# Routing with the next image's projection, images written out, the experts in one stage

### What does this kernel compute?

```python
# opens each image: group norm, then inside _L0_conv_ref
xz = gn(x) @ W_in; xh, z = split(xz)
xc = depthwise_conv3x3(xh)
xp = xc @ W_xproj                      # dt_r, B, C
dt = softplus(dt_r @ W_dt + b_dt); dtN = dt @ W_dtN + b_dtN
...                                    # scan over 2304 tokens, three attentions, bit shifts
# closes the program: t = t + _L3_ffn_ref(layernorm(t)), all images together
probs = softmax(xf @ gate_w.T); topk_vals, topk_idx = top_k(probs, 2)
topk_vals = topk_vals / topk_vals.sum(-1)
pos = cumsum(onehot(flat_e)) - 1       # place in the expert's list, in token order
keep = pos < C
buf[flat_e, pos] = xf[token_ids]       # 8 experts
h = gelu(buf @ w1 + b1); expert_out = h @ w2 + b2
out = sum over the two experts of gathered * topk_vals * keep
```

### Which lines change?

- The bodies of the projection and of the routing become functions that return their engines' programs. A new stage runs both: the routing of image b and the projection of image b + 1, in the order shown below for each engine. The first image's projection and the last image's routing stay stages of their own.
- The rows are sent in the same stage as the routing that placed them, not in the next projection.
- Images are written out by Python instead of looped over.
- The projection's lasting tiles and the tiles of the three attentions are taken from one block of SBUF memory.
- The eight experts run in one stage of 48 batches; the weights of expert e + 1 are requested during expert e. One image's t is requested during each of the eight experts, into SBUF, and the combine sums into it there.

```diff
+def l3_route_and_project(nc, A, k, b, m):
+    with ExitStack() as ctx, stage(nc, PROJECT + " " + ROUTE + " sent marked") as (block, z):
+        p = project_programs(nc, A, k, m, z, tiles(nc, ctx, "l0_project_"))
+        r = route_programs(nc, A, k, b, z, tiles(nc, ctx, "l3_route_"))
+        @block.sync
+        def _(sp):
+            r.put(sp)                      # t of image b to HBM
+            sp.wait_ge(z.r_saved, 16)
+            sp.wait_ge(z.r_a_rdy, len(GROUPS))
+            p.load(sp, b + 1)              # x of image b + 1 into the same tile
+            r.gates(sp)
+        @block.tensor
+        def _(pe):
+            r.transposes(pe)
+            p.transposes(pe)
+            r.counts(pe)
+            p.matmuls(pe, counted=z.r_based)
+        @block.scalar
+        def _(act):
+            nc.scalar.preload_act_table_set(LN_EXP)
+            r.activations(act)
+            p.copies(act)
+            p.activations(act)
+        @block.gpsimd
+        def _(pool):
+            p.clear(pool)
+            pool.wait_ge(z.r_a_rdy, len(GROUPS))
+            pool.wait_ge(z.r_routed, 1)
+            send_rows(nc, pool, A, k, z.sent, z.marked)
+        @block.vector
+        def _(dve):
+            link = linker(dve, z.r_link)
+            r.choose(dve, link)            # norm, softmax, the two experts
+            p.groups(dve)                  # group norm of the next image, up to gpad
+            r.place(dve, link)             # counts, places, gates
+            p.main(dve)                    # convolution, softplus, split
...
-def l3_expert(nc, A, k, e):
+def l3_experts(nc, A, k):
...
-    NB = 2 * NX
+    NB = NE * NX
...
+        def weights(sp, e):
+            i = e % 2
+            if e >= 2:
+                sp.wait_ge(z.o_ps, (e - 1) * NX)
+                sp.wait_ge(z.o_sb, (e - 1) * NX)
+                sp.wait_ge(z.h_sb, (e - 1) * NX * NF)
+            sp.dma_start(w1[:, i], A["L3_ffn_w1"][e]).then_inc(w_in[i], 16)
...
+                weights(sp, 0)
+                weights(sp, 1)
+                images = A["t"].shape[0]
+                for q in range(1, NB):
+                    if q >= 3:
+                        sp.wait_ge(z.tr_ps, q - 2)
+                        sp.wait_ge(z.at_rdy, q - 2)
+                    sp.dma_start(x[:, q % 3], rows("buf", q)).then_inc(x_in[q % 3], 16)
+                    if q % NX == 3 and 1 <= q // NX < NE - 1:
+                        weights(sp, q // NX + 1)
+                    if q % NX == 5 and q // NX < images:
+                        sp.dma_start(k.t[:, q // NX], A["t"][q // NX]).then_inc(z.t_in, 16)
+                sp.wait_ge(z.t_in, 16 * images)
...
 def l3_combine(nc, A, k, images, out):
-        x, y, gate = t("x", [P, RING, NT, C]), t("y", [P, RING, NT, 2, C]), t("gate", [P, RING, NT, 2])
+        y, gate = t("y", [P, RING, NT, 2, C]), t("gate", [P, RING, NT, 2])
...
             if b >= RING:
                 engine.wait_ge(z.summed, b - RING + 1)
-                engine.wait_ge(stored[i], 16 * (b // RING))
             engine.dma_start(gate[:, i], A["gate"][b]).then_inc(x_in[i], 16)
-            engine.dma_start(x[:, i], A["t"][b]).then_inc(x_in[i], 16)
...
-                act.dma_start(out[b].rearrange("(j p) c -> p j c", p=P), x[:, i]).then_inc(stored[i], 16)
+                act.dma_start(out[b].rearrange("(j p) c -> p j c", p=P), k.t[:, b]).then_inc(stored[i], 16)
...
-        with nc.Fori(0, images) as b:
-            with ExitStack() as l0:
...
-                l0_project(nc, A, k, b, m)
-                l0_scan(nc, A, k, b, m)
-                l0_finish(nc, k, m)
-            l1_attention(nc, k)
-            l2_attention(nc, A, k)
-            l2_ffn(nc, k)
-            l3_attention(nc, A, k)
-            l3_route(nc, A, k, b)
-        send_last(nc, A, k)
-        with nc.Fori(0, NE // 2) as e:
-            l3_expert(nc, A, k, e)
+        with ExitStack() as work:
+            k.arena = Arena(nc, work, 3 * NH2 * T + 2512 + T)
+            m = l0_tiles(k)
+            l0_project(nc, A, k, 0, m)
+            for b in range(images):
+                image(nc, A, k, b, m)
+                if b + 1 < images:
+                    l3_route_and_project(nc, A, k, b, m)
+            l3_route(nc, A, k, images - 1)
+        k.t = k.sb("t", [P, images, NT, C])
+        l3_experts(nc, A, k)
         l3_combine(nc, A, k, images, out)
```

More of the change, by code:

```diff
@@ L128, in tiles, with __init__, take, tile @@
 def tiles(nc, ctx, prefix=""):
-    return lambda name, shape, dt=F32: ctx.enter_context(nc.sbuf_tensor(prefix + name, shape, dt))
+    return lambda name, shape, dt=F32: ctx.enter_context(nc.sbuf_tensor(f"{prefix}{name}_{next(SERIAL)}", shape, dt))
+class Arena:
+    def __init__(self, nc, ctx, words):
+        self.nc, self.words, self.at = nc, words, 0
+        self.memory = tiles(nc, ctx)("work", [P, words])
+    def take(self, shape, dt):
+        n, size = 1, 2 if dt in (BF16, F16) else 4
+        for d in shape[1:]:
+            n *= d
+        words = -(-n * size // 64) * 16
+        if self.at + words > self.words:
+            return None
+        ap = self.memory[0:shape[0], self.at:self.at + words]
+        self.at += words
+        ap = (ap if dt == F32 else ap.bitcast(dt))[:, 0:n]
+        names = "abcd"[:len(shape) - 1]
+        return ap if len(shape) == 2 else ap.rearrange("p (" + " ".join(names) + ") -> p " + " ".join(names), **dict(zip(names, shape[1:])))
+    def tiles(self, ctx, prefix=""):
+        self.at = 0
+        own = tiles(self.nc, ctx, prefix)
+        def tile(name, shape, dt=F32):
+            ap = self.take(shape, dt)
+            return own(name, shape, dt) if ap is None else ap
+        return tile
 def linker(engine, sem):
@@ L357, in copy_groups @@
             nc.scalar.activation(d, s, ACT.Identity, bias=bias, scale=scale).then_inc(sb, 1)
-def l0_project(nc, A, k, b, m):
[L368 to L382, removed]
+PROJECT = ("x_in tr_ps tr_sb link gn_ps ve lnv rstd g main_ps main_sb xp_ps xp_sb dt_ps "
+           "dt_abs a_link dt_ln relu dt_rdy dtn_ps split clear conv c_link db_link db_rdy")
@@ new lines, with project_programs, load, transposes @@
+ROUTE = ("r_link r_ve r_lnv r_rstd r_a_rdy r_tr_ps r_tr_sb r_lg_ps "
+         "r_exp_in r_exp_out r_m_rdy r_cnt r_routed r_based r_saved")
+Project = namedtuple("Project", "load transposes matmuls copies activations clear groups main")
+Route = namedtuple("Route", "put gates transposes counts activations choose place")
+def project_programs(nc, A, k, m, z, t):
+    bank = k.bank
+    RING = 3
+    xT = t("xT", [P, T])
+    st, mv, sm = t("gn_st", [P, len(GROUPS), 6]), t("gn_mv", [P, 2]), t("gn_sm", [P, 8])
+    xp = t("xp", [SPLIT_ROWS, RING, CH])
+    bc = t("bc", [DS, RING, 2, CH])
+    hpad = t("hpad", [P, SIDE + 2, SIDE + 2])
+    res = t("res", [SPLIT_ROWS, 2, CH])
+    ab, rl = t("ab", [P, NH2, CH]), t("rl", [P, NH2, CH])
+    span = [(r * SIDE, n * SIDE) for r, n in CHUNKS]
+    NC = len(CHUNKS)
+    def load(sp, b):
+        x = A["x"][bass.ds(b, 1)].rearrange("a (j p) c -> p (a j) c", p=P)
+        for p in range(0, P, P // 2):
+            sp.dma_start(k.X[p:p + P // 2], x[p:p + P // 2]).then_inc(z.x_in, 16)
+    def transposes(pe):
+        pe.wait_ge(z.x_in, 32)
+        transpose_tiles(nc, pe, k, k.X, z.tr_ps, z.tr_sb)
+    def matmuls(pe, counted=None):
+        pe.wait_ge(z.link, 2)
+        nc.tensor.matmul(bank[:, 4, 0:1], k.cst("gn"), mv[:, 0:1], start=True, stop=True).then_inc(z.gn_ps, 1)
+        pe.wait_ge(z.link, 5)
+        nc.tensor.matmul(bank[:, 5, 0:1], k.cst("gn"), sm[:, 2:3], start=True, stop=True).then_inc(z.gn_ps, 1)
+        pe.wait_ge(z.g, 1)
+        def ring(j):
+            if j >= 4:
+                pe.wait_ge(z.main_sb, j - 3)
+        def grid(c, dy, dx):
+            r, n = CHUNKS[c]
+            return m.gpad[:, r + dy:r + dy + n, dx:dx + SIDE]
+        for c in range(NC):
+            ring(c)
+            nc.tensor.matmul(bank[:, c % 4, 0:span[c][1]], k.w_h1[:], grid(c, 1, 1), start=True, stop=True).then_inc(z.main_ps, 1)
+        for c in range(NC + 2):
+            if c < NC:
+                n, j = span[c][1], NC + c
+                ring(j)
+                for tap in range(9):
+                    ins = nc.tensor.matmul(bank[:, j % 4, 0:n], k.w_tap[:, tap, :], grid(c, tap // 3, tap % 3),
+                                           start=tap == 0, stop=tap == 8)
+                ins.then_inc(z.main_ps, 1)
+            if 1 <= c <= NC:
+                q, (t0, n) = c - 1, span[c - 1]
+                pe.wait_ge(z.main_sb, NC + q + 1)
+                pe.wait_ge(z.conv, q + 1)
+                if q:
+                    pe.wait_ge(z.xp_sb, q)
+                for h in range(NH2):
+                    ins = nc.tensor.matmul(bank[0:SPLIT_ROWS, 4, 0:n], k.w_xp[:, h, :], m.xc[:, h, t0:t0 + n],
+                                           start=h == 0, stop=h == NH2 - 1)
+                ins.then_inc(z.xp_ps, 1)
+                pe.wait_ge(z.xp_sb, q + 1)
```

(165 more changed lines are left out.)

347 lines of the change are left out of this document (124 added, 223 removed).

### Where does the old version spend its time?

The page is one execution under the profiler, slowest core; times in us unless marked ns, Lnnn a source line. Parts: engine busy times, 40 slices in busy tenths (PEclk is TensorE's granted clock), DMA queues, the critical chain, the costliest instruction groups (busy, mean ns, idle before and its releaser), DMA issues. The chain is left out here.

```text
span 9932.1 us, 119201 instructions
## 1 busy us (share of the span) xinstructions
PE 7573.5 (76%) x42302; PEld 3659.1 (37%) x42302; DVE 6666.4 (67%) x12455; ACT 4574.4 (46%) x7374; POOL 2943.2 (30%) x2091
## 2 busy tenths in 40 slices
PE   5787778797787967877786977879678777869574
PEld 2352235422353223523354223532235232532353
DVE  5867686585956777576866858667775868668213
ACT  3543544354543635435544545436454355435321
POOL 4700164002801056001730028010560027300332
PEclk9987899888997989978998889879899789988897
DMA  2010000100010000100001000100001000010125
GB/s 90 1 49 1 12 19 1 49 1 20 10 31 19 1 30 1 50 1 15 15 1 49 1 26 1 44 7 1 24 1 49 1 12 10 1 49 1 31 59 185
DMA packets 144629, 240.38 MB, mean 24 GB/s; under 512 B 38379, under 2 KB 109974, under 8 KB 137464
## 3 DMA queue, kind: packets, MB, share of 16 engines
q1 hardware_dynamic: 108944, 199.01, 7.1%
q0 software_dynamic: 16512, 24.07, 0.8%
q10 hardware_dynamic: 18560, 9.44, 0.3%
HBM read 136.31 MB, written 122.79 MB: 26 GB/s over the span
## 5 line engine op out<-in xcount | busy, mean ns | idle before, releaser
L1735 DVE TENSOR_REDUCE l_attention_mx<-bank 128x1 f32<-128x512 f32 (+3 forms) x2880 | 1746.7, 657 | 489.5 <-PE bank L1585 245.8
L1678 ACT ACTIVATE l_attention_pr<-bank 128x1024 f32<-128x1024 f32 (+3 forms) x1856 | 1402.6, 798 | 902.6 <-PE bank L1599 894.9
L720 POOL TENSOR_TENSOR l_scan_hc<-l_scan_state,l_scan_cbc 128x960 f32<-128x960 f32 (+1 forms) x640 | 1357.0, 2136 | 141.0 <-DVE l_scan_state L697 133.5
L628 PE MATMUL bank<-l_scan_hc,cf 128*128 128x480 f32 (+1 forms) x2560 | 1137.4, 564 | 16.5 <-POOL l_scan_hc L720 16.5
L1582 PE MATMUL bank<-l_attention_K,l_attention_Q 48*128 48x512 f16 (+3 forms) x3200 | 1077.9, 400 | 86.4 <-DVE l_attention_mx L1735 64.7
L697 DVE TENSOR_TENSOR_SCAN l_scan_state<-bank,l_scan_end,l_scan_u 128x480 f32<-128x480 f32 (+1 forms) x1024 | 1119.2, 1145 | 7.1 <-ACT bank L665 7.1
L1701 POOL TENSOR_SCALAR_AFFINE_SELECT l_attention_pr<-l_attention_pr 128x256 f32<-128x256 f32 x576 | 232.9, 408 | 2581.5 <-ACT l_attention_pr L1678 2577.0
L1599 PE MATMUL bank<-l_attention_Q,l_attention_K 51*128 51x512 f16 (+3 forms) x3712 | 784.0, 344 | 63.4 <-DMA l_attention_Q<-l_attention_rows 35.8
L1613 PE MATMUL bank<-l_attention_pr,l_attention_V 128*32 128x512 f32 (+3 forms) x7424 | 814.6, 513 | 0.0
L644 ACT ACTIVATE l_scan_cbc<-bank 128x480 f32<-128x480 f32 (+1 forms) x640 | 354.7, 554 | 816.6 <-POOL l_scan_hc L720 624.8
L958 PEld LDWEIGHTS bank<-l_attention_V,l_attention_pr 128*128 128x128 f32 x5184 | 691.9, 194 | 54.8 <-ACT l_attention_pr L996 3.2
(11 more groups left out here) (355 smaller groups left out, 12337.9 us busy)
## 6 DMA issues: line engine op xcount, KB each, us to landing
dram_parts<-l_attention_hl SPq DMA_DIRECT2D x64, 576.0 KB, 10.8
l_attention_Q<-dram_parts SPq DMA_DIRECT2D x48, 576.0 KB, 7.3
l_attention_K<-dram_parts SPq DMA_DIRECT2D x48, 576.0 KB, 7.9
dram_y<-dram_zero SPq DMA_DIRECT2D x16, 1152.0 KB, 8.0
l_combine_y<-dram_y SPq DMA_DIRECT2D x8, 2304.0 KB, 17.0
dram_buf<-A SPq DMA_DIRECT2D x10, 1188.0 KB, 13.9
l_expert_xe<-dram_buf SPq DMA_DIRECT2D x48, 247.5 KB, 3.1
X<-in_x SPq DMA_DIRECT2D x16, 576.0 KB, 8.3
```

Source lines behind the costliest of these rows:

```text
L628: ins = nc.tensor.matmul(o, k.cst("ident"), hc[:, q % LAG, h, 0:w], start=False, stop=n == DS - 1)
L720: nc.gpsimd.tensor_tensor(hc[:, s % LAG, :, 0:w], state[:, s % LONG, :, 0:w], mid(cbc[:, s % RING, 0:w], NH2), ALU.mult).then_inc(z.hc_rdy, 1)
L1678: nc.scalar.activation(pr[:, at:at + 2, c0:c0 + w], bank[:, 2 * (e % 2):2 * (e % 2) + 2, c0:c0 + w], ACT.Exp).then_inc(z.p_rdy, 1)
L1735: nc.vector.tensor_reduce(mx[:, units[u][0], h0:h0 + 2 * nh - 1:2, j, m0 // GN], bank[:, first_bank((what, x)), 0:nh * n * P].rearrange("p ...
```

### How fast was the old version?

| what | value |
|---|---|
| time of the profiled execution | 9933.83 us |
| span in its trace | 9932.1 us |
| mean granted TensorE clock | 0.878 |
| busy in the span: PE, DVE, ACT, POOL | 76%, 67%, 46%, 30% |
| instructions of all engines | 119201 |
| instruction fetches, two queues | 5.67 and 2.19 MB |
| first pass of the loop: first memset (L495) to gates (L1870) | 46.8 to 1210.7 us |
| last pass, the same | 8146.1 to 9283.7 us |
| window 9290 to 9345 (last send): PE busy, POOL busy | 0.00 and 35.95 us |
| window 9480 to 9610 (experts): PE busy, DMA share | 100.35 us, 0.21 |
| window 9850 to 9932 (combine): DVE busy, DMA share, rate | 66.84 us (252 instructions), 0.99, 364 GB/s |
| combine: first DMA issued | 9829.11 us |
| first expert stage: first load issued; the second's | 9346.49; 9466.96 us |

### What did the forecast say?

No engine was taken to be at its limit at the three places changed; the stages there are chains with an idle TensorE. Savings 132 + 58 + 11 + 3 = 204 us; predicted 9765 us, range 9725 to 9812.

### Faster or slower?

The kernel now needs 1.7% less time.

The changed kernel takes 9796.35 us (median of 4, 9789.5 to 9798.69) against 9963.46 us before (4 runs, 9936.14 to 9966.43). The ratio is 0.9832, with a 95% interval of 0.9820 to 0.9844: 167 us less. In a second comparison the ratio was 0.9825 (0.9809 to 0.9841). The two traced executions differ by less, 9932.1 against 9787.8 us, because the one of the kernel before was one of its quickest: 9933.83 us, where its medians in the three comparisons are 9948 to 9963.

The account below looks back on a forecast made before the run.

Parts of the forecast that it names:

- The seam: Between images, seven times: x requested once the old image is normalised, saving 18.8 us each, 132 us in all.
- The experts: Expert stages: run in one stage, TensorE's 21.5 us gaps at three changes of expert give 58 us.
- The combine: Final combine: t loaded during the experts, VectorE's sums become the limit, 92 instead of 103 us, 11 us saved.
- The merged last send: Tail, after the last routing: dropping the separate stage around the last send gives 3 us.
- Fresh code: Every stage of unrolled images: new code could cost 184 us, time 9,995 us; under 4 us a pass expected; slower 0.03.

### Why was the prediction right, and what it missed?

The forecast was 9765 us with a range to 9812, and 9796 was measured: 167 us gained, where the forecast's terms add up to 204 (which alone would give 9759; the forecast was set 6 us above). Between the two traces the four terms, seams, experts, combine and merged send, came to 114, 61, 10 and 0 us, 185 in all, and stages whose work is unchanged took 41 us of it back. The main cause of the gain is that seven times an image's routing and the next image's projection no longer wait for one another. With that alone put back as two stages the kernel took 0.9936 of the time before instead of 0.9832, so the fused seam is worth about 103 us, give or take 20. The second cause is the tail, 71 us: with it alone, in the old loop, the kernel took 0.9929. Writing the images out alone gave 1.0007, so nothing measurable.

- **The seam, forecast 7 x 18.8 = 132 us; the term was mis-sized, 114 us were measured between the two traces (147.6 to 131.3 us a seam), and 99 us in a second trace of the changed kernel (133.4).** The mechanism held: x is requested as soon as the old image is normalised, the placing of the rows (9 us) stands between the grid and the convolution on VectorE, and the projection then runs as before. The part that is found: GpSimd's three clearings moved to the stage's start, where they meet VectorE. A tensor_scalar of 18 columns, 0.18 us before, took 2.44 us: it began inside the third clearing and ended with it (1194.00 + 3.94 = 1197.94 us; 1195.53 + 2.44 = 1197.97 us), so the request for x left 2.3 us late. With the clearing moved behind the normalisation the instruction took 0.18 us, and the kernel 16 us less, by medians whose intervals overlap. The forecast had taken the normalisation's duration from the old stage, in which GpSimd was idle. Not all of the seam's gain is the fusion's: seams of two stages take 147.6 us in the loop and 145.7 us in written-out code, so some 2 us each, 13 in all, come with leaving the loop, which is why the fusion alone is worth 103 us and not 114.
- The Trainium skill, page "SBUF — State Buffer", section "SBUF: two separate sides", says of the ports that VectorE and GpSimd share that "whichever of {DVE op in a 2-port perf mode, or with two SBUF inputs (only against a GpSimd op that reads SBUF); GpSimd op} starts first gets the pair for the whole instruction; the other fully blocks". The trace agrees, if this tensor_scalar runs in such a mode, which the trace does not show: it waited to the clearing's end, and a tensor_tensor and a scalar_tensor_tensor inside the same clearing, a memset that reads nothing, took their 0.18 us each.
- **The experts, forecast 58 us: held.** The stages fell from 482.75 to 421.84 us, 61 us. Weights and t arrived beside the batches at a DMA share of 0.32, and after the first batches TensorE waited for no load. Its clock in the stage rose from 0.91 to 0.97: in the kernel before it was 0.50 for some 20 us around each of the three idle seams (9460 to 9480.4 us at the first).
- **The combine, forecast 103 to 92 us by VectorE as the new limit: held**, 92.8 us. Taking t's 9.4 MB out is worth 10 us and not the 26 that its bytes suggest, since VectorE's 76.4 us, plus 16 us for the first load and the last store, were right behind the DMA.
- **The merged last send, forecast 3 us: missed**, 86.2 against 85.75 us. The term had the routing keep its length. GpSimd's first copy did come 2.5 us sooner behind the placing of the rows, but the routing up to there took 34.6 instead of 31.5 us: TensorE's clock stayed at 0.50 through the whole stage, where it was 0.58 in the old routing stage, and it was busy for 12.51 instead of 9.42 us.
- **Fresh code, the way in which it could have been slower: absent in the sum.** It was forecast at under 4 us a pass; written out alone, the kernel was 7 us slower with an interval from 3 us faster to 16 us slower, and the bytes of instructions did not grow (7.86 MB looped, 7.59 MB in the changed kernel).
- **What no step had: stages whose work the change does not touch take another time.** The third block's attention, 2192 matmuls each time, took between 374.2 and 386.6 us in the kernels run here, at a granted clock of 0.88 to 0.84, with the other engines' busy times equal within 0.6% where they were read. In the traced executions it cost the changed kernel 37 us more than the kernel before. It goes with the clock: looped and written-out code both take 380.5 us at 0.86, and with a short pause ahead of it the changed kernel's attention took 374.4 us at 0.88 in one image and 386.6 us at 0.84 in another. Yet the two codes differ in how often the quick case comes: the 374.2 us at 0.88 came in 7 of 16 images in two traces with the loop, and in 40 images of five written-out traces without a pause the stage was never below 379.5 us. With the images written out and nothing else changed, this attention took 30 us more in the eight images and the second block's 10 us more, while the seams and the stage behind the scan took 32 us less, and the sum came out even. So in these traces writing the images out gains in the seams and behind the scan and loses as much in the attentions. In medians less is missing than in the pair of traces: the kernel before had been traced in one of its quickest executions (9933.83 us, where its medians are 9948 to 9963).
- The Trainium skill, page "TensorE: Matmul & The Clock Gate", section "What's actually happening", says that the activity is judged on a free-running schedule that does not restart with a kernel. The traces agree: the same changed kernel, traced twice, took 382.2 and 386.3 us in the first image's attention, and 381.9 us at a clock of 0.85 and 379.7 us at 0.87 in the second's.

What stays open: which idle gaps inside the attention decide whether its clock falls, why the looped kernel met the quick case in 7 of 16 images and the written-out ones did not, and so whether the 374 us can be had in all eight images on purpose. That wasn't tried.

### What carries over to other kernels?

Two stages that wait for different things are worth running as one; price it by moving each chain's start to its last real dependence, and put on every engine that both use the other chain's work in between. When work moves beside other work, look again at the rows you price from: they were measured with a neighbour idle, and here a GpSimd memset held a tensor_scalar of VectorE's from 0.18 to 2.44 us. A change that measures nothing in all can still be a gain in one stage and a loss in another, as writing the images out was. And compare kernels stage by stage, with the granted clock beside each time, before a difference in an untouched stage is explained by the change.

### What did the hardware show that was not expected?

- Third attention stage, same instructions: 374.2 us at a granted clock of 0.88, 380.5 us at 0.86, 386.6 us at 0.84; looped and written-out code agree at the same clock, and the same program differs from one execution to the next.
- One VectorE tensor_scalar of 18 columns: 0.18 us alone, 2.44 us beside a GpSimd memset of 3.94 us.
- Passing from one pass of the instruction loop to the next: GpSimd's first instruction came 4.2 us after the barrier, and the sync engine's first DMA 0.7 us; 0.1 us each in written-out code.
